# Opening transfers and jobs reordered, staging buffers added, and large loads held behind small row writes in a fused attention and expert kernel

## The diff under test

In the opening, the context of batch 0 is loaded at once into `tok2`, ahead of the weights; the biases and the mask follow the first two weights. Keys and queries of groups 1 and 2 are staged in `tok` and `tok2`. ScalarE and VectorE take the opening's splits and reads in another order. The last job (v 1) is cut in four pieces, one after each pair of maxima, and the value bias comes after the maxima. In the units, the context loads of the next batch, the residual load and some stores are issued only when the rows of the next unit's maxima have landed (`rows_landed`); x is loaded in unit 5 of the batch before, the residual in unit 0 rather than unit 7; spills of keys are issued one unit earlier, and GpSimd's residual additions stand in unit 2. Some of VectorE's statistics stand later within a unit.

```diff
+        def staged(kind, g):
+            if g in (1, 2):
+                half = slice(0, 2) if kind == "k" else slice(2, 4)
+                return (tok if g == 1 else tok2)[:, half, :].bitcast(F32R)
+            return (k_st if kind == "k" else q_st)[:, :, :]
...
             load_x(0)
-            load_ctx(0, 0)
-            load_ctx(0, 1)
-            for dst, src in ((b_q, bq), (b_k, bk), (b_v, bv)):
-                sp.dma_start(dst[:, :], src).then_inc(consts_in, 16)
...
-            load_keep(0)
+            for t in range(CT):
+                sp.dma_start(tok2[:, t, :], rows(ctxT, 0, t)).then_inc(ctx0_in[t], 16)
             for n, name in enumerate(WEIGHT_ORDER):
                 if n >= 2:
                     sp.wait_ge(w_lo_done, n - 1)
                 sp.dma_start(w_f[:, n % 2], wT[name].rearrange("(c p) d -> p c d", p=P)).then_inc(w_in[n % 2], 16)
                 if n == 1:
-                    for t in range(2, CT):
-                        sp.wait_ge(ctx_lo_done, t - 1)
-                        load_ctx(0, t)
+                    load_keep(0)
+                    for dst, src in ((b_q, bq), (b_k, bk), (b_v, bv)):
+                        sp.dma_start(dst[:, :], src).then_inc(consts_in, 16)
...
+            def rows_landed(unit):
+                sp.wait_ge(mx_rows, MX_ROWS * (unit + 2))
...
                     if u == 0:
                         stack_row(b, 1)
+                        if first:
+                            sp.wait_ge(xT_lo_done, KT)
+                            load_x(1)
+                        rows_landed(unit)
                         if not last:
-                            sp.wait_ge(xT_lo_done, KT * (b + 1))
-                            load_x(b + 1)
                             load_ctx(b + 1, 0)
                             load_ctx(b + 1, 1)
+                        if not first:
+                            load_residual(b - 1)
+                    if u == 1:
+                        spill_k(NG * b + 3, 3)
                     if u == 2:
+                        spill_q(NG * b + 3, 3)
+                        rows_landed(unit)
                         if not last:
                             for t in range(2, CT):
                                 sp.wait_ge(ctx_lo_done, CT * (b + 1) + t - 1)
                                 load_ctx(b + 1, t)
-                        spill_k(NG * b + 3, 3)
-                        spill_q(NG * b + 3, 3)
+                            load_keep(b + 1)
...
+                    if u == 5 and b + 2 < B:
+                        sp.wait_ge(xT_lo_done, KT * (b + 2))
+                        load_x(b + 2)
...
+                    if u in (4, 5, 6) and not last:
+                        spill_k(NG * (b + 1) + u - 4, u - 4)
                     if u == 6:
-                        if not last:
-                            stack_row(b + 1, 0)
+                        rows_landed(unit)
+                        if not first:
+                            store_router(b - 1, 0)
+                            store_xn(b - 1)
...
-            pe.wait_ge(consts_in, 5 * 16)
             pe.wait_ge(pool_init, POOL_INIT)
-            for n, (kind, t) in enumerate(PROLOGUE):
+            for n, (kind, t) in enumerate(PROLOGUE[:-1]):
                 if t == 0 and kind in WEIGHT_ORDER:
-                    pe.wait_ge(w_lo_done, 4 if kind == "v" else WEIGHT_ORDER.index(kind) + 1)
+                    pe.wait_ge(w_lo_done, WEIGHT_ORDER.index(kind) + 1)
                 whole(-1, kind, t, ps_job[n % 2], read_out(-1, *PROLOGUE[n - 2]) if n >= 2 else None)
-            pe.wait_ge(bv_done, 1)
-            for c in range(CT):
-                last = nc.tensor.matmul(ps_bias, bv_cols[:, c, :], w_f[:, 1, c, :], start=(c == 0), stop=(c == CT - 1))
-            last.then_inc(bias_done, 1)
             pe.wait_ge(q_stack, 3 * 16)
             pe.wait_ge(k_stack, 3 * 16)
             pe.wait_ge(row_stack, 3 * 16)
             for pair in range(HG):
                 for qt in range(QT):
                     scores_max(0, 0, pair, qt)
+                projection(-1, *PROLOGUE[-1], ps_job[1], read_out(-1, *PROLOGUE[-3]), pair)
             maxima(0)
+            pe.wait_ge(bv_done, 1)
+            pe.wait_ge(consts_in, 5 * 16)
+            pe.wait_ge(w_lo_done, 4)
             for c in range(CT):
                 last = nc.tensor.matmul(ps_bias, bv_cols[:, c, :], w_f[:, 1, c, :], start=(c == 0), stop=(c == CT - 1))
             last.then_inc(bias_done, 1)
...
-            split_ctx(0, 0, None)
-            split_ctx(0, 1, None)
-            for t in range(KT):
-                normed(0, t)
+            for t in range(CT):
+                split_ctx(0, t, None)
+            split_w(0, "k")
+            normed(0, 0)
+            normed(0, 1)
+            begin("lt", 0)
+            normed(0, 2)
+            begin("lt", 1)
+            normed(0, 3)
+            begin("lt", 2)
+            begin("lt", 3)
+            split_w(1, "q")
...
+            begin("k", 0)
+            begin("q", 0)
+            split_w(2, "v")
+            begin("k", 1)
+            split_w(3, "o")
+            begin("q", 1)
...
-                    if u in (3, 4) and not first:
-                        statistics2(b, 2 * u - 5)
...
                     fill("a", "k", "o")
+                    if u == 3 and not first:
+                        statistics2(b, 1)
...
-                    if u == 0 and not first:
-                        for t in range(1, KT):
-                            residual_bias(b - 1, t)
+                    if u == 2 and not first:
+                        residual_bias(b - 1, 0)
+                        residual_bias(b - 1, 1)
```

More of the change, by code:

```diff
@@ L159, in attention @@
         ctx_in = [sem(f"ctx_in{i}") for i in range(2)]
+        ctx0_in = [sem(f"ctx0_in{i}") for i in range(CT)]
         ctx_hi_done, ctx_lo_done = sem("ctx_hi_done"), sem("ctx_lo_done")
@@ L197, in attention @@
         PROLOGUE = OF_BATCH_AFTER
-        READ_BESIDE = [range(0, 2), range(2, 6), range(6, 8), range(8, len(PROLOGUE) - 1)]
         EPILOGUE = [("o", t) for t in range(KT)] + [("rt", 0), ("rt", 1), ("rs", 0), ("rt", 2), ("rt", 3), ("rs", 1)]
@@ L264, in of_values, with spilled @@
             return KT * (b + 1) + t + 1 if t < 2 else KT * b + t + 1
+        def staged(kind, g):
[3 more added lines that the diff above has]
+            return (k_st if kind == "k" else q_st)[:, :, :]
+        def spilled(eng, s, g):
+            if g == 3:
+                eng.wait_ge(s, 16)
+            elif g > 3:
+                eng.wait_ge(s, 16 * g)
         block = ctx.enter_context(nc.Block())
@@ L291, in spill_q @@
                 sp.wait_ge(q_lo_done, g + 1)
-                sp.dma_start(q_parts[t], q_st[:, :, :].bitcast(F32)).then_inc(q_spill, 16)
+                sp.dma_start(q_parts[t], staged("q", g).bitcast(F32)).then_inc(q_spill, 16)
             def spill_k(g, t):
@@ L296, in spill_k @@
                 sp.wait_ge(k_lo_done, g + 1)
-                sp.dma_start(k_parts[t], k_st[:, :, :].bitcast(F32)).then_inc(k_spill, 16)
+                sp.dma_start(k_parts[t], staged("k", g).bitcast(F32)).then_inc(k_spill, 16)
             def stack(g, t):
@@ L328, in _ @@
             load_x(0)
-            load_ctx(0, 0)
-            load_ctx(0, 1)
-            for dst, src in ((b_q, bq), (b_k, bk), (b_v, bv)):
-                sp.dma_start(dst[:, :], src).then_inc(consts_in, 16)
-            sp.dma_start(bo_row[:, :], bo.rearrange("(o d) -> o d", o=1).broadcast_to([P, D])).then_inc(consts_in, 16)
-            sp.dma_start(wg[:, :, :], wgT).then_inc(consts_in, 16)
-            load_keep(0)
+            for t in range(CT):
+                sp.dma_start(tok2[:, t, :], rows(ctxT, 0, t)).then_inc(ctx0_in[t], 16)
             for n, name in enumerate(WEIGHT_ORDER):
@@ L340, in _ @@
                 if n == 1:
-                    for t in range(2, CT):
-                        sp.wait_ge(ctx_lo_done, t - 1)
-                        load_ctx(0, t)
+                    load_keep(0)
+                    for dst, src in ((b_q, bq), (b_k, bk), (b_v, bv)):
+                        sp.dma_start(dst[:, :], src).then_inc(consts_in, 16)
+                    sp.dma_start(bo_row[:, :], bo.rearrange("(o d) -> o d", o=1).broadcast_to([P, D])).then_inc(consts_in, 16)
+                    sp.dma_start(wg[:, :, :], wgT).then_inc(consts_in, 16)
             stack_row(0, 0)
@@ L348, in _ @@
             for t in (1, 2):
+                if t == 2:
+                    sp.wait_ge(k_spill, 32)
+                    sp.wait_ge(q_spill, 32)
                 spill_k(t, t)
                 spill_q(t, t)
+            def rows_landed(unit):
+                sp.wait_ge(mx_rows, MX_ROWS * (unit + 2))
             def body(b, first, last):
@@ L354, in body @@
                     unit = UNITS * b + u
-                    if u in (5, 6, 7) and not last:
-                        spill_k(NG * (b + 1) + u - 5, u - 5)
                     if u % 2 == 0 and not (last and u == 6):
```

(114 more changed lines are left out.)

## The program it belongs to

```python
x = x + attention(_layernorm(x), ctx, ctx, mask, wq, bq, wk, bk, wv, bv, wo, bo)
x = x + experts(_layernorm(x), Wg, W1, W2, W3)

def attention(q, k, v, mask, ...):
    qh, kh, vh = heads(q @ wq.T + bq), heads(k @ wk.T + bk), heads(v @ wv.T + bv)
    scores = einsum('bhqd,bhkd->bhqk', qh, kh) / sqrt(32)
    scores = where(mask == 0, -1e9, scores)
    return softmax(scores) @ vh  -> heads joined -> @ wo.T + bo

def experts(x, Wg, W1, W2, W3):      # each expert takes its 1024 best tokens
    top_vals, token_idx = top_k((x @ Wg.T).T, 1024)
    w = softmax(top_vals)
    h = silu(xg @ W1) * (xg @ W3)
    out.at[token_idx].add((h @ W2) * w)
```

## The kernel as it stood

| | |
|---|---|
| time, median of three runs | 3002.06 us (3001.97 to 3004.32) |
| profiled execution | 2997.17 us, span 2995.2 us |
| TensorE (PE) busy | 2803.3 us, 94% |
| VectorE (DVE) busy | 1805.2 us, 60% |
| ScalarE (ACT) busy | 1299.6 us, 43% |
| GpSimd (POOL) busy | 1519.3 us, 51% |
| PE busy in 0 to 80 us | 47.1 us |
| PE busy in 300 to 1600 us | 1268.93 us |

### Its profile

How to read it: one execution, slowest core, us unless ns; L and a number is a source line. 1 busy time by engine, 2 the same in 40 slices (tenths; PEclk the granted TensorE clock), 3 DMA queues, 4 the chain that set the end, 5 groups by cost and what they waited for, 6 DMA issues and landing times. The chain is left out here.

```text
span 2995.2 us, 47479 instructions
## 1 busy us (share of the span) xinstructions
PE 2803.3 (94%) x17985; PEld 2175.1 (73%) x17985; DVE 1805.2 (60%) x2818; ACT 1299.6 (43%) x2202; POOL 1519.3 (51%) x1004
## 2 busy tenths in 40 slices
PE   5999999999999999999999961899999999999998
PEld 3677777777777777777777741688888888788887
DVE  4777777777777777777777748534344353535331
ACT  3555656565565566566556531222223232222221
POOL 2787787788778778778777742111111111111111
PEclk8999999999999999999999985899999999999999
DMA  5355555546545564554655421132333241323321
GB/s 176 111 152 164 157 142 157 158 133 174 164 124 158 152 174 130 168 151 125 172 164 145 122 93 56 57 84 65 89 73 84 56 112 37 103 56 84 86 37 18
DMA packets 147817, 349.02 MB, mean 117 GB/s; under 512 B 16496, under 2 KB 18032, under 8 KB 141488
## 3 DMA queue, kind: packets, MB, share of 16 engines
q1 hardware_dynamic: 131248, 311.93, 35.6%
q0 software_dynamic: 14336, 33.56, 6.3%
q10 hardware_dynamic: 2048, 1.05, 0.1%
HBM read 227.33 MB, written 117.70 MB: 115 GB/s over the span
## 5 line engine op out<-in xcount | busy, mean ns | idle before, releaser
L664 ACT ACTIVATE probs<-ps_exp 128x512 f32<-128x512 f32 x1024 | 610.5, 598 | 439.0 <-PE ps_exp L495 427.1
L849 DVE TENSOR_REDUCE mx<-ps_max 128x1 f32<-128x512 f32 x1024 | 670.3, 685 | 169.4 <-PE ps_max L485 164.0
L996 POOL TENSOR_TENSOR psumk<-psumk,probs 128x1024 f32<-128x1024 f32 x256 | 613.1, 2395 | 27.9 <-ACT probs L664 2.2
L1694 POOL DMA_INDIRECT out<-y,idx_out x64 | 102.8, 1606 | 920.8 <-DVE y L1590 710.3
L996 POOL TENSOR_TENSOR psumk<-probs 128x1024 f32<-128x1024 f32 x128 | 304.8, 2381 | 338.6 <-PE ps_av L523 312.4
L495 PEld LDWEIGHTS ps_exp<-qs,ks 100*128 100x128 f32 x2048 | 366.6, 190 | 144.2 <-DMA qs<-rows 48.7
L495 PE MATMUL ps_exp<-qs,ks 100*128 100x256 f32 x2048 | 434.5, 295 | 30.0 <-DMA qs<-rows 27.8
L485 PE MATMUL ps_max<-ks,qs 98*128 98x512 f32 x1024 | 398.8, 410 | 16.1 <-DVE mx L849 11.3
L1448 PE MATMUL ps_h<-exT_hi,ew_hi 128*128 128x512 f32 x1024 | 402.2, 393 | 1.5 <-DVE exT_lo L1566 1.5
L1448 PE MATMUL ps_h<-exT_lo,ew_hi 128*128 128x512 f32 x1024 | 399.6, 390 | 0.0
L1448 PE MATMUL ps_h<-exT_hi,ew_lo 128*128 128x512 f32 x1024 | 399.1, 390 | 0.0
(11 more groups left out here) (206 smaller groups left out, 4918.2 us busy)
## 6 DMA issues: line engine op xcount, KB each, us to landing
qs<-q_parts SPq DMA_DIRECT2D x192, 256.0 KB, 4.6
ks<-k_parts SPq DMA_DIRECT2D x192, 256.0 KB, 6.7
w_stage<-in_weights SPq DMA_DIRECT2D x48, 1024.0 KB, 5.0
tok<-in_x SPq DMA_DIRECT2D x32, 1024.0 KB, 6.8
k_parts<-k_st SPq DMA_DIRECT2D x64, 512.0 KB, 3.0
q_parts<-q_st SPq DMA_DIRECT2D x64, 512.0 KB, 6.0
ctx_f<-in_ctx SPq DMA_DIRECT2D x64, 256.0 KB, 7.4
out<-tok SPq DMA_DIRECT2D x64, 256.0 KB, 4.3
```

The lines of the kernel that those rows point to most:

```text
L664: nc.scalar.activation(probs[:, kt, h, :], ps_exp[:, h, :], ACT.Exp, scale=SCALE).then_inc(exp_done, 1)
L849: nc.vector.tensor_reduce(out=mx[:, qt, pair:pair + 1], in_=ps_max[:, qt, :], axis=AX_X, op=ALU.max).then_inc(max_done, 1)
L996: nc.gpsimd.tensor_tensor(out=psumk[:, :, :], in0=probs[:, 0] if step == 0 else psumk[:, :, :], in1=probs[:, step + 1], op=ALU.add).then_i ...
L1694: pool.indirect_dma_start(out=out, out_offset=bass.IndirectOffsetOnAxis(ap=idx_out[:, i:i + 1], axis=0), in_=y[:, i % HTT, :], in_offset=N ...
```

## Expected

The prediction took PE to bound attention, about 31 us idle between 300 and 1600 us. It summed 18 + 17 + 2 - 1 = 36 us, so 3002 - 36 = 2966 us, range 2946 to 2990 us.

## On the chip

Faster: a run takes 1.7% less time than it did.

The kernel takes 2950.91 us (median of four runs, 2949.02 to 2952.16) where it took 3002.01 us in the runs made beside them; the ratio is 0.983, 95% interval [0.9813, 0.9847]. That is 51.1 us less. The profiled execution took 2949.02 us with a span of 2947.2 us, against 2997.17 us and 2995.2 us before.

The account below looks back on a forecast made before the run.

Parts of the forecast that it names:

- The opening: Before the first exponentials: their scores start near 55 us instead of 72.74 us, 18 us saved.
- The maximum rows queued behind large loads: In attention's units: PE waits 26.4 us for maximum rows; holding the loads back takes away some 17 us.
- new collisions: In attention's units: 1 us taken back from the gain.
- The waits for VectorE's maxima: In attention's units: 7.5 us of PE waits shrink by perhaps 2 us with the later statistics.
- The way to the other side: SyncE's in-order queue delays spills and stacks; PE waits 0.9 us at some 60 group starts, 54 us: 3020 us; slower 0.07.

## Looking back

### Why the prediction was right in its direction and too small

The main cause of the 51.1 us is three parts of about the same size that act apart: the opening (15.9 us saved when it was changed alone), the place of the second norm's statistics on VectorE (18.0 us lost when it alone was put back), and the moved and held transfers in the units (the eight steps of a batch) together with GpSimd's moved residual additions (17.7 us lost when these alone were put back). Their sum is 51.6 us. The last two figures compare medians of runs made at different times; by the ratios to the kernel before they are 21 and 18 us. With intervals of about 0.0016 in each ratio, the first figure is sure to some 5 us and the other two, as differences of two ratios, to some 7 us.

- **The opening** was forecast at 18 us, with the first scores for exponentials near 55 us. They started at 55.53 instead of 72.74 us, and alone it saved 15.9 us. The mechanism and the size hold: the split of the k weight and the late half of the context no longer stand between transposes and projections (the first projection started at 19.85 instead of 28.12 us), and own staging removed the wait for a spill.
- **The maximum rows queued behind large loads**, small writes that TensorE's scores wait for, were forecast at 17 of the 26.4 us that TensorE waited for them, less 1 us for new collisions. With transfers and residual additions put back the kernel lost 17.7 us and TensorE's waits for rows were 26.1 us again. So the net figure came out, but partly by luck, since both of its terms were too small: the waits fell to 1.6 us, so nearly all of them went, and the collisions took back more than 1 us. By the lengths of the units in 14 batches, 25.8 us were gained in units 0 and 6 and 9.9 us lost in units 1 to 3. What takes the waits away is the holding of the large loads until the rows have landed: with only that left out and all new places kept, the kernel took 3008.16 us, 57 us more, waited 48.4 us for rows, and lost clock behind many of these waits. The new places by themselves are worse than the old ones. In unit 2 a spill, context and mask then stand directly ahead of the rows, and the second row is issued late because of GpSimd's residual additions; the share of each was not tried.
- **The waits for VectorE's maxima** were the term that was mis-sized: I took 2 us of the 7.5 us of waits shown. With the statistics alone put back ahead of the maxima the kernel took 18 us more. The idle times shown understate such waits, since TensorE's records overlap: where the profile showed 0.26 us of idle time, 0.43 us passed from start to start beyond the usual 0.23 us. Units 3 and 4 of every batch from 1 to 14 were each 0.6 us longer with the statistics there, as much as these put the maxima off; that is 16.6 us, where 7.5 us of waits had been shown.
- **The new collisions**, taken as 1 us, show as 6.0 us of waits for ScalarE's exponentials at the start of unit 3. The trace gives their chain: VectorE waits 3.09 us for a residual addition that GpSimd now does in unit 2, the low part of the maximum rows is late by that, ScalarE stands still before the write of that row, and its exponentials are late. No run put the residual additions alone back, so what they cost in time was not measured.
- **The way to the other side**, SyncE's queue delaying the stacks by its waits, did not come about: TensorE waited 2.2 us for the mask rows in all and had no listed wait for stacks.

The forecast sum of 36 us was therefore short by 15 us, nearly all of it in the term for VectorE's maxima.

### What to carry to other kernels

A small write that the busiest engine waits for should not be issued behind megabytes: hold the bulk on its queue until the small write has landed, and look at each bulk transfer's new place, as one moved without such a wait can be worse than where it was. On an engine whose records overlap, size a repeated wait by the spacing of starts, or by the number of instructions in equal stretches, and not by the idle time shown. On a helper engine that stands in a loop with the busiest one, put work that is not urgent behind the instructions that free its buffers, even where the helper is idle a quarter of the time, as VectorE was here (980 of 1300 us busy).

### What the runs showed of the hardware

Two writes of 4 KB from ScalarE's queue, issued 0.6 us apart, had landed 2.3 us after the first was issued when the bulk was held. With 1.5 MB issued 3 us earlier on SyncE's queue it was 5.3 us until TensorE went on. In a unit where a spill, context, mask and a store were issued around the rows it was 7.6 us after the first and 4.8 us after the second, which was issued 2.8 us behind the first because its data were late.

I had not expected so short a wait to cost clock. With the hold on the large loads left out, TensorE waited 2.66 us in a stretch of 5 us in which it was busy for 2.34 us; the granted clock was 0.85 in that stretch and 0.50, the 1.2 GHz level, for the next 4 us. It did not follow every such wait: behind one of 2.84 us, the longest, the clock stayed at 1.00, and the 99 matmuls of the unit took 13.1 us instead of 15.9 us at a mean of 0.80. The waits of up to 1.4 us in the kernel before left it at 1.00 from 300 to 1600 us.
